# Frame encoder: another order of the steps of neighbouring sequences on TensorE, ScalarE and VectorE

## The diff under test

No operation is added to or taken from the work per sequence; what changes is which sequence's step stands where in a slot. On VectorE a slot now begins with the values of sequence s (its scores are made at the end of the slot before), then takes the output of s-1, then forms the score products of s+1 and does the norms of s. take_output(s-1) thus comes after contexts(s) as before, but last_values moves from before contexts to the end of the slot. On TensorE the three H items of s-1 open the slot, E follows, and then all three parts of second(s-1) in one run, with OT and residual behind. On ScalarE the Gelu of s-1 opens the slot; the copies KV0 and KV1 close the slot before, behind a new wait (last_done) for last_values. The inverses get two buffers, there is one slot more at the start, and Q and E run one sequence further ahead.

```diff
-        var, root, inv = (sb(n, [NT, 3, K]) for n in ("var", "root", "inv"))
+        var, root, inv = sb("var", [NT, 3, K]), sb("root", [NT, 3, K]), sb("inv", [NT, 2, 3, K])
...
-        SLOTS = range(-2, NB + 2)
-        STATS = range(-1, NB + 2)
+        SLOTS = range(-3, NB + 2)
+        STATS = range(-3, NB + 1)
+        stat = lambda s: START + s + 4
...
-        STEPS = (("HT", -2), ("KV0", -2), ("KV1", -2), ("XT", -1), ("Q0", 1), ("H0", -1), ("H1", -1), ("H2", -1), ("Q1", 1),
-                 ("Q2", 1), ("E", 2), ("OT", 0))
+        STEPS = (("H0", -1), ("H1", -1), ("H2", -1), ("E", 3), ("OT", 0), ("HT", -1), ("Q0", 2), ("Q1", 2), ("XT", 0), ("Q2", 2),
+                 ("KV0", -1), ("KV1", -1))
+        inverse = lambda n, f: inv[:, (f - 3, f, f + 1)[n] % 2, n, :]
...
-                    if is_seq(s - 1):
-                        if what == "H2":
-                            second(s - 1, range(8), (0,))
-                        elif what == "Q1":
-                            second(s - 1, range(8), (1,))
-                        elif what == "Q2":
-                            second(s - 1, (8, 9), (0, 1))
-                if is_seq(s):
-                    residual(s)
+                    if what == "E" and is_seq(s - 1):
+                        second(s - 1, range(8), (0,))
+                        second(s - 1, range(8), (1,))
+                        second(s - 1, (8, 9), (0, 1))
+                    if what == "OT" and is_seq(s):
+                        residual(s)
...
                 else:
                     slots = (0, 8) if what == "KV0" else (8, 10)
+                    act.wait_ge(last_done, START + f)
...
             for s in SLOTS:
+                steps(s, ("H0", "H1", "H2", "E", "OT"))
                 if is_seq(s - 1):
-                    square_residual(s - 1)
+                    square_output(s - 1)
+                if is_seq(s):
+                    square_residual(s)
                 if s in STATS:
+                    act.wait_ge(inverted, stat(s - 1))
                     nc.scalar.copy(root[0:1, 0, 0:1], core.eps[0:1, 0:1]).then_inc(squared, 1)
-                steps(s, ("HT",))
+                steps(s, ("HT", "Q0"))
                 if s in STATS:
-                    act.wait_ge(summed, START + s + 2)
+                    act.wait_ge(summed, stat(s))
                     nc.scalar.activation(root[:, :, :], var[:, :, :], ACT.Sqrt, bias=core.eps[0:NT, 0:1], scale=1.0 / D).then_inc(
                         rooted, 1)
-                    act.wait_ge(inverted, START + s + 2)
-                steps(s, ("KV0", "KV1", "XT"))
-                if is_seq(s):
-                    act.wait_ge(centered, START + s + 1)
-                    nc.scalar.activation(e[:, :, :, :], e[:, :, :, :], ACT.Exp, scale=float(HD) ** -0.5).then_inc(exp_done, 1)
-                steps(s, ("Q0",))
+                steps(s, ("Q1",))
                 if is_seq(s - 2):
                     act.wait_ge(centered2, START + s - 1)
                     nc.scalar.activation(s2[:, :, 0:K], s2[:, :, 0:K], ACT.Exp, scale=float(HD) ** -0.5).then_inc(exp2_done, 1)
-                steps(s, ("H0", "H1", "H2", "Q1", "Q2", "E", "OT"))
-                if is_seq(s - 1):
-                    square_output(s - 1)
+                if is_seq(s + 1):
+                    act.wait_ge(centered, START + s + 2)
+                    nc.scalar.activation(e[:, :, :, :], e[:, :, :, :], ACT.Exp, scale=float(HD) ** -0.5).then_inc(exp_done, 1)
+                steps(s, ("XT", "Q2", "KV0", "KV1"))
...
             for s in SLOTS:
                 if is_seq(s):
-                    score_products(s)
-                    dve.wait_ge(products_made, START + s + 1)
-                    sum_scores(range(5))
-                if s in STATS:
-                    spreads(s)
-                if is_seq(s):
-                    sum_scores(range(5, 8))
-                if s in STATS:
-                    invert(s)
-                if is_seq(s - 1):
-                    scale_residual(s - 1)
-                if is_seq(s):
-                    own_done(sum_scores((8, 9)))
-                    subtract_maxima(s)
-                if is_seq(s - 2):
-                    dve.wait_ge(inverted, START + s + 2)
-                    last_scores(s - 2)
-                if is_seq(s):
                     dve.wait_ge(exp_done, START + s + 1)
                     for q in range(K):
                         value_products(q, s % 2)
                     own_done(nc.vector.tensor_reduce(sums[:, :, :], e[:, :, :, :], AX, ALU.add))
                     own_done(nc.vector.reciprocal(sums[:, :, :], sums[:, :, :]))
-                if is_seq(s - 2):
-                    last_values(s - 2)
-                if is_seq(s):
                     contexts(s)
                 if is_seq(s - 1):
                     take_output(s - 1)
                 if is_seq(s + 1):
                     add_bias(s + 1)
+                    score_products(s + 1)
+                if is_seq(s - 2):
+                    last_scores(s - 2)
+                if is_seq(s + 1):
+                    dve.wait_ge(products_made, START + s + 2)
+                    own_done(sum_scores(range(5)))
+                if s in STATS:
+                    spreads(s)
+                if is_seq(s + 1):
+                    own_done(sum_scores(range(5, 8)))
+                if s in STATS:
+                    invert(s)
+                if is_seq(s):
+                    scale_residual(s)
+                if is_seq(s + 1):
+                    own_done(sum_scores((8, 9)))
+                    subtract_maxima(s + 1)
+                if is_seq(s - 2):
+                    last_values(s - 2).then_inc(last_done, 1)
```

More of the change, by code:

```diff
@@ L2614, in window_encoder @@
         freed = [sem(f"freed{n}") for n in range(3)]
-        squared, summed, rooted, inverted = (sem(n) for n in ("squared", "summed", "rooted", "inverted"))
+        squared, summed, rooted, inverted, last_done = (
+            sem(n) for n in ("squared", "summed", "rooted", "inverted", "last_done"))
         products_made = sem("products_made")
@@ L2811, in take @@
                 elif what in ("Q0", "Q1", "Q2"):
-                    i, u = int(what[1]), f % 2
+                    i, u, by = int(what[1]), f % 2, inverse(0, f)
+                    act.wait_ge(inverted, stat(f - 3))
                     for k in range(4 * i, min(4 * i + 4, K)):
                         at = k // 2 % 2 * 3 * D
-                        nc.scalar.activation(qk[:, u, k, :], pair[0:NT, k % 2, at:at + 2 * D], ACT.Copy, scale=inv[:, 0, k:k + 1])
+                        nc.scalar.activation(qk[:, u, k, :], pair[0:NT, k % 2, at:at + 2 * D], ACT.Copy, scale=by[:, k:k + 1])
                         ins = nc.scalar.activation(v[:, u, :, k], pair[0:NT, k % 2, at + 2 * D:at + 3 * D], ACT.Copy,
-                                                   scale=inv[:, 0, k:k + 1])
+                                                   scale=by[:, k:k + 1])
                 elif what in ("OT", "XT", "HT"):
@@ L2929, in spreads @@
             def spreads(s):
-                dve.wait_ge(squared, START + s + 2)
+                dve.wait_ge(squared, stat(s))
                 nc.vector.tensor_reduce(var[:, :, :], sq[:, :, :, :], AX, ALU.add).then_inc(summed, 1)
             def invert(s):
-                dve.wait_ge(rooted, START + s + 2)
-                nc.vector.reciprocal(inv[:, :, :], root[:, :, :]).then_inc(inverted, 1)
+                dve.wait_ge(rooted, stat(s))
+                nc.vector.reciprocal(inv[:, s % 2, :, :], root[:, :, :]).then_inc(inverted, 1)
             def scale_residual(f):
-                dve.wait_ge(inverted, START + f + 3)
+                dve.wait_ge(inverted, stat(f))
                 if f:
@@ L2942, in scale_residual @@
                     ins = nc.vector.tensor_tensor(x2[:, par::2, :], bW[0:NT, par, 0:NP * D].rearrange("p (j f) -> p j f", f=D),
-                                                  bc(inv[:, 1, par::2], D, 2), ALU.mult)
+                                                  bc(inverse(1, f)[:, par::2], D, 2), ALU.mult)
                 ins.then_inc(x2_ready, 1)
@@ L2985, in last_scores @@
                 wait_taken(dve, "KV1", f)
-                own_done(nc.vector.scalar_tensor_tensor(out=q2[:, :], in0=q2[:, :], scalar=inv[:, 2, K - 1:K], in1=bq2[:, :],
+                own_done(nc.vector.scalar_tensor_tensor(out=q2[:, :], in0=q2[:, :], scalar=inverse(2, f)[:, K - 1:K], in1=bq2[:, :],
                                                         op0=ALU.mult, op1=ALU.add))
@@ L2992, in last_scores @@
                 now = s2[:, :, 0:K]
-                own_done(nc.vector.tensor_tensor(now, now, bc(inv[:, 2, :], NH, 1), ALU.mult))
+                own_done(nc.vector.tensor_tensor(now, now, bc(inverse(2, f), NH, 1), ALU.mult))
                 own_done(nc.vector.tensor_tensor(now, now, bc(s2[:, :, K], K, 2), ALU.add))
@@ L3000, in last_values @@
```

(2 more changed lines are left out.)

## The program it belongs to

```python
h = win.reshape(B * P, K, D) @ w_in + b_in
h = h + _sinusoidal_pe(K, D_MODEL)[None]
causal = jnp.where(jnp.tril(jnp.ones((K, K), bool)), 0.0, neg_inf)
for l in range(N_LAYERS):                                  # 2 layers
    hn = _layernorm(h, ln1_g[l], ln1_b[l])
    qkv = hn @ wqkv[l] + bqkv[l]
    ...
    scores = jnp.einsum('nqhd,nkhd->nhqk', q, k) / jnp.sqrt(jnp.asarray(dh, h.dtype))
    attn = jax.nn.softmax(scores + causal, axis=-1)
    o = jnp.einsum('nhqk,nkhd->nqhd', attn, v).reshape(N, K, D_MODEL)
    h = h + o @ wo[l] + bo[l]
    hn = _layernorm(h, ln2_g[l], ln2_b[l])
    h = h + jax.nn.gelu(hn @ w1[l] + b1[l], approximate=False) @ w2[l] + b2[l]
z = h[:, -1] @ w_out + b_out
```

## The kernel as it stood

| | |
|---|---|
| time, median of 3 | 8796.1 us |
| profiled execution, its own time | 8806.3 us |
| its span | 8804.4 us |
| busy over the span: TensorE, VectorE, ScalarE, GpSimd | 69%, 58%, 41%, 13% |
| busy from 1000 to 1500 us, inside the encoder: TensorE, VectorE, ScalarE | 415.07, 464.63, 293.74 of 500 us |
| granted TensorE clock in that stretch | 0.59 |

### Profiler output for the unedited kernel

The page is one execution under the profiler, slowest core; times in us unless marked ns, Lnnn a source line. Parts: engine busy times, 40 slices in busy tenths (PEclk is TensorE's granted clock), DMA queues, the critical chain, the costliest instruction groups (busy, mean ns, idle before and its releaser), DMA issues. The chain is left out here.

```text
span 8804.4 us, 88841 instructions
## 1 busy us (share of the span) xinstructions
PE 6051.3 (69%) x27714; PEld 4354.8 (49%) x27714; DVE 5115.3 (58%) x10701; ACT 3651.5 (41%) x9940; POOL 1153.7 (13%) x1212
## 2 busy tenths in 40 slices
PE   6888888888778882629997093647775666665456
PEld 5666766666556661516665082334443333433323
DVE  7999999999233332053335013238887666666746
ACT  4555565555323330112222022436665566566200
POOL 0000000000000006610001771000000000000375
PEclk6555565655555555555555555558887555555555
DMA  1000000000000001410000150000000000000022
GB/s 23 1 1 1 1 1 1 1 1 1 1 1 0 0 0 43 105 41 0 0 0 33 27 149 31 0 3 1 1 1 3 0 0 0 0 0 0 20 61 82
DMA packets 161165, 139.76 MB, mean 16 GB/s; under 512 B 95663, under 2 KB 140402, under 8 KB 158926
## 3 DMA queue, kind: packets, MB, share of 16 engines
q1 hardware_dynamic: 130990, 110.86, 4.5%
q0 software_dynamic: 29856, 25.02, 1.3%
HBM read 94.20 MB, written 41.11 MB: 15 GB/s over the span
## 5 line engine op out<-in xcount | busy, mean ns | idle before, releaser
L2780 PE MATMUL L0t_bW<-L0t_w,L0t_hidden 128*124 128x64 f32 (+1 forms) x2560 | 522.5, 386 | 120.8 <-ACT L0t_hidden L2825 120.8
L2780 PEld LDWEIGHTS L0t_bW<-L0t_w,L0t_hidden 128*124 128x124 f32 x2560 | 482.0, 290 | 185.2 <-ACT L0t_hidden L2825 132.8
L2337 ACT ACTIVATE L2f_probs<-L2f_probs,L2f_negmax 124x124 f32<-124x124 f32 x1024 | 316.4, 388 | 95.2 <-DVE L2f_negmax L2414 94.7
L2815 ACT ACTIVATE L0t_qk<-L0t_bP,L0t_inv 124x128 f32<-124x128 f32 x640 | 241.4, 377 | 274.3 <-PE L0t_bP L2728 273.9
L1412 ACT ACTIVATE L3a_probs<-L3a_probs,L3a_negmax 124x124 f32<-124x124 f32 x512 | 196.4, 385 | 254.0 <-DVE L3a_negmax L1480 254.0
L360 ACT ACTIVATE L1a_probs<-L1a_bS,L1a_negmax 124x124 f32<-124x124 f32 x512 | 178.3, 375 | 289.0 <-DVE L1a_negmax L395 289.0
L3083 POOL MEMSET L0z_xT<- 1x496 f32 x2 | 1.0, 506 | 2231.4 <-POOLq L60 2231.3
L2948 DVE TENSOR_REDUCE L0t_score<-L0t_prod 124x4 f32<-124x64 f32 (+9 forms) x640 | 289.7, 512 | 2.2
L2658 DVE TENSOR_TENSOR L0t_prod<-L0t_v,L0t_e 124x64 f32<-124x64 f32 (+9 forms) x640 | 286.1, 520 | 3.5 <-ACT L0t_e L2870 3.5
L2653 DVE TENSOR_TENSOR L0t_prod<-L0t_qk 124x64 f32<-124x64 f32 (+9 forms) x640 | 284.2, 516 | 2.2
L2961 DVE TENSOR_REDUCE L0t_o<-L0t_prod 124x64 f32<-124x64 f32 (+9 forms) x640 | 278.3, 508 | 0.1
(11 more groups left out here) (798 smaller groups left out, 16453.1 us busy)
## 6 DMA issues: line engine op xcount, KB each, us to landing
L1f_w<-in_L1f_w SPq DMA_DIRECT2D x188, 128.0 KB, 2.1
L3f_w<-in_L3f_w SPq DMA_DIRECT2D x93, 195.0 KB
L0f_w<-in_L0f_w SPq DMA_DIRECT2D x140, 128.0 KB, 2.1
L1f_sorted<-L1f_zeros SPq DMA_DIRECT2D x4, 1527.5 KB, 10.8
L1f_xs<-L1f_sorted SPq DMA_DIRECT2D x47, 130.0 KB, 2.5
L0f_sorted<-L0f_zeros SPq DMA_DIRECT2D x4, 1137.5 KB, 8.4
L0f_xs<-L0f_sorted SPq DMA_DIRECT2D x35, 130.0 KB, 2.4
L0t_frames<-in_L0t_frames SPq DMA_DIRECT2D x8, 532.0 KB, 13.6
```

The lines of the kernel that those rows point to most:

```text
L2337: ins = nc.scalar.activation(p, p, ACT.Exp, bias=negmax[:, s % 2, n, e:e + 1])
L2780: mm = nc.tensor.matmul(region(k), hidden[:, k % 2, m, cols(k // 2)], w2[:, m, 0:width(k)], start=False, stop=(m == 1), skip_group_check=True)
L2815: nc.scalar.activation(qk[:, u, k, :], pair[0:NT, k % 2, at:at + 2 * D], ACT.Copy, scale=inv[:, 0, k:k + 1])
```

## Measured

The edit cost 0.61% of the run time.

The changed kernel takes 8851.99 us (median of 5 executions, 8832.75 to 8877.41); the kernel before takes 8801.79 us in as many. The ratio is 1.0061, 95% interval [1.0043, 1.0079]: 50 us slower. The profiled execution of the changed kernel is its slowest one, 8877.41 us with a span of 8875.5 us (before: 8804.4 us), so the difference is read here from the encoder alone.

A forecast was written before the change was run, and what follows sets the result against it. VectorE was taken to bound the encoder. It would wait about 5.5 us a slot instead of 2.06 us, 3.4 us longer over 63 slots, +215 us, giving about 9010 us, range 8890 to 9080.

The forecast's parts named there:

- the direction: Whole kernel: slower, +215 us to about 9010 us; chance of slower 0.86.
- The gain: VectorE's wait for the squares: the new order should remove it, with some 3 us of slack.
- The path to the other wait: ScalarE and TensorE from VectorE's slot start through second product: about 16.1 us, against 10.6 us of VectorE work.
- the length of E and second product: On TensorE: E takes 2.33 us and the 40 matmuls of the second product 8.9 us, together 11.2 us.
- The opposite case that the prediction named: TensorE's clock stays high, E and second product halve to 5.6 us, new wait vanishes, about 8670 us; faster 0.10.

## Afterwards

### Why the prediction had the direction right and the size wrong

The forecast was 9010 us, in a range of 8890 to 9080 us; the changed kernel took 8851.99 us and the kernel before 8801.79 us. The main cause of the measured outcome: VectorE waits longer for the second product of the feed-forward, the 40 matmuls whose sum take_output reads, 185.3 us over the encoder instead of 62.0 us, and this is more than the 74.6 us that it no longer waits for the squares (83.3 to 8.7 us). The balance, 48.7 us, is nearly all of the 53.3 us by which the encoder ends later. The causal test is the run in which only item E (the embedding matmuls of a later sequence) was put behind the second product: that wait fell to 50.0 us, and the kernel took 8749.47 us, 0.9934 [0.9904, 0.9963] of the one before, where the change as made is at 1.0061.

- The gain was right. The forecast was that the wait for the squares goes away with some slack left; 8.7 us of 83.3 us are left, and the slots without any wait take 32.0 us instead of the 33.65 us of an average slot before.
- The path to the other wait was right, step by step. Forecast: from the start of VectorE's slot, 4.6 us of copies, table load and first Gelu, then E, then the second product, against 10.6 us of VectorE's work. The trace of the changed kernel has E 4.86 us behind the start and VectorE ready 10.6 us behind it.
- The step that failed is the length of E and second product, which was taken over from the old order as if the clock went with it. It was put at 11.2 us (2.33 and 8.9 us), from a slot of the kernel before in which the dense run of matmuls had a granted clock of 0.50. In the changed kernel E took 1.30 us in 52 of 64 slots, at a clock of 1.00 where it was read, and the second product 4.60 to 8.66 us, 7.26 us on average over the 64: the clock falls during it in most slots. From the start of E to the end of the second product it was 8.6 us on average instead of 11.2 us. The wait came out at 2.78 us a slot ((185.3 - 9.9) / 63, without the last slot, which drains the pipeline) and not at 5.5 us. A slot therefore grew by 0.84 us (33.65 to 34.49), not by 3.4 us.
- Where the assumption did hold, the number did too: with extra matmuls in TensorE's pause some slots had the low clock from end to end, E took 2.33 us and the second product 8.65 us, and the wait was 5.18 us with a slot of 37.1 us.
- The opposite case that the prediction named, the clock staying high so that the new wait vanishes and the kernel gets faster, is what came in part: 11 of 64 slots had no wait, the others a part of it. It was taken as a whole that is true or false; slots of both kinds stand beside each other in one trace. So the direction was right by a small margin: with 32.0 us for a slot without a wait, an average wait under some 1.65 us (an estimate, 33.65 - 32.0) would have made the encoder faster, and it was 2.78 us.

The trace before held a warning that the one slot read did not show. The first 16 matmuls of the second product stood there right behind the H items (the hidden layer), where E and all 40 stand now. They took 3.57 us in the slot read, but 1.94 or 1.95 us in 22 of 64 slots, as in the slot behind it:

```profile
1047.19 1.95 PE L2780 MATMUL L0t_bW<-L0t_w,L0t_hidden 128*124 128x64 f32 x16 [1.90 <-ACT L0t_hidden L2825]
```

E stood at the end of the dense run, and took 2.33 us in 58 of 64 slots. So both lengths occurred at the place to which the work was moved.

What decides when the clock falls is not settled. With extra matmuls that cut TensorE's wait ahead of the transposes XT from 441.3 to 177.9 us the kernel took 8853.39 us, 1.0052 of the one before against 1.0061 without them, and its profiled execution had a clock of 0.81 from 1000 to 1500 us, with TensorE busy 401.9 us, where the changed kernel had 0.66 and 352.9 us. With the first Gelu ahead of the copies TensorE was busy only 298.8 us there, and the clock was 0.75. So more work on TensorE went with a higher clock and less work did too, and the pause is not the reason by itself. The part of VectorE's wait that an even later take_output could save is also limited: with it 3.9 us further back in the slot the wait fell to 17.0 us, but 82.9 us of waiting for the square root came up, and the kernel took 8787.55 us, 0.9973 of the one before.

### What to carry to other kernels

When a reordering puts a stretch of TensorE's work into another neighbourhood, its durations do not travel with it: give each such term both of its lengths, at 1.2 and at 2.4 GHz. A length that nearly every slot shows is no safer (E: 2.33 us in 58 of 64 slots before, 1.30 us in 52 of 64 after). Look instead, in several slots, at what the clock does to the work that stands now where the stretch will stand, and expect a mixture where it is one. Work that nobody waits for soon (here E) belongs behind the matmuls that another engine waits for; that one move turned a loss of 0.61% into a gain of 0.66%. And before an item is moved ahead, follow the ring of buffers: the next item in the same queue can hang on the one that was overtaken. Here the first Gelu was moved ahead of two copies; the next matmuls of the hidden layer waited for the buffers that those copies free, and E started 6.8 us into VectorE's slot instead of 4.9 us.

### What the runs showed of the hardware

The granted clock fell while TensorE was working without a break: in the changed kernel a run of E and 40 matmuls of 128x64 began at 2.4 GHz (E took 1.30 us) and went on at 1.2 GHz, with a mean of 0.64 and TensorE busy 8.46 of 8.46 us; the 40 took 7.42 us, against 4.60 us at 1.00 throughout. It stayed low through dense work: in the kernel before it was 0.50 from 1014 to 1026 us, with TensorE busy all 12 us. The stretch ahead of the first of these, in which TensorE ran the 64x496 matmuls of H with gaps between them (3.26 us busy of 5.27), had 0.92:

```profile
1053.00:1058.27 5.27, 3.26 (x20) 1.64 (x22) 5.21 (x13) 4.90 (x13) 0.00 (x0) 0.92 0.00 0
```

So neither a pause nor a dense run alone tells the clock of the matmuls that follow; the same 40 took 4.60 us in 13 of 64 slots and 8.65 or 8.66 us in 12, in one execution.

The time of an execution went with its mean granted clock, also with one and the same kernel: ten executions with the extra matmuls ran from 8802.95 us at 0.613 to 8901.80 us at 0.599, and five of the changed kernel from 8832.75 us at 0.591 to 8877.41 us at 0.581.
